# Layer norms of a two-layer transformer: normalising moved to ScalarE as scale and shift, with statistics by pairs and a later root

**Profiler page.** How to read it: one execution, slowest core, us unless ns; L and a number is a source line. 1 busy time by engine, 2 the same in 40 slices (tenths; PEclk the granted TensorE clock), 3 DMA queues, 4 the chain that set the end, 5 groups by cost and what they waited for, 6 DMA issues and landing times.

```text
span 568.0 us, 9502 instructions
## 1 busy us (share of the span) xinstructions
PE 521.9 (92%) x3272; PEld 393.4 (69%) x3272; DVE 365.7 (64%) x963; ACT 332.3 (59%) x601; POOL 272.9 (48%) x287
## 2 busy tenths in 40 slices
PE   6889999999998898989999999798899998898996
PEld 6756665566543597878878888577577674577885
DVE  3787777876773468496486556966777776427242
ACT  4147777877686645635464444374577767665441
POOL 8176353343240256658957577332423223245473
PEclk9979999999999999989999999897999999999799
DMA  7200000000100022222332223000000000003122
GB/s 270 97 2 1 1 10 1 2 0 18 41 0 29 27 85 84 63 78 68 100 92 77 84 84 93 20 1 1 1 2 1 1 2 1 2 29 84 57 57 74
DMA packets 10414, 24.69 MB, mean 43 GB/s; under 512 B 1664, under 2 KB 3200, under 8 KB 10368
## 3 DMA queue, kind: packets, MB, share of 16 engines
q1 hardware_dynamic: 10368, 24.10, 13.7%
HBM read 23.04 MB, written 1.05 MB: 42 GB/s over the span
## 4 chain that ended last, share of the span: by engine, by line
PE 70%; DVE 16%; ACT 7%; issue 4%; POOL 2%; DMA 0%; DVEq 0%; ACTq 0%
PE psum L332 12%; PE psum L334 11%; PE psum L333 11%; PE psum L459 10%; PE psum L482 9%; PE psum L469 8%; PE psum L394 5%; DVE maxes L785 2%; DVE normed L720 2%; ACT probsT L1118 2%; PE psum L338 2%; DVE masked_scores L791 2%; DVE resid L987 2%; PE psum L630 1%; PE psum L446 1%
## 5 line engine op out<-in xcount | busy, mean ns | idle before, releaser
L1118 ACT ACTIVATE probsT<-psum 128x512 f32<-128x512 f32 (+3 forms) x256 | 128.7, 520 | 72.0 <-PE psum L469 70.1
L1296 POOL TENSOR_TENSOR we_lo<-stage_w,we_hi 128x768 fp32r<-128x768 f32 x46 | 85.5, 1859 | 86.8 <-ACT we_hi L1183 86.4
L459 PE MATMUL psum<-kT,qT 128*128 128x512 f32 (+3 forms) x256 | 108.5, 429 | 12.8 <-DVE maxes L791 5.4
L785 DVE TENSOR_REDUCE maxes<-psum 128x1 f32<-128x512 f32 x128 | 85.9, 686 | 31.7 <-PE psum L459 30.5
L469 PE MATMUL psum<-qT,kT 128*128 128x512 f32 (+3 forms) x256 | 96.8, 389 | 5.0 <-ACT probsT L1118 4.4
L459 PEld LDWEIGHTS psum<-kT,qT 128*128 128x128 f32 x256 | 50.1, 196 | 50.3 <-DVE maxes L785 24.3
L791 DVE CUSTOM_DVE_ANT_0 masked_scores<-psum,causal_mask 128x128 f32<-128x128 f32 (+3 forms) x128 | 60.8, 487 | 29.8 <-PE psum L459 29.0
L332 PE MATMUL psum<-xT_hi,we_hi 128*128 128x512 f32 x184 | 75.1, 408 | 0.0
L333 PE MATMUL psum<-xT_lo,we_hi 128*128 128x512 f32 x184 | 73.4, 399 | 0.0
L334 PE MATMUL psum<-xT_hi,we_lo 128*128 128x512 f32 x184 | 73.4, 399 | 0.0
L469 PEld LDWEIGHTS psum<-qT,kT 128*128 128x128 f32 x256 | 49.3, 194 | 27.8 <-ACT probsT L1118 14.1
(11 more groups left out here) (142 smaller groups left out, 1042.7 us busy)
## 6 DMA issues: line engine op xcount, KB each, us to landing
stage_w<-in_stream_w SPq DMA_DIRECT2D x46, 384.0 KB, 3.0
stage_qkv<-in_wqkv SPq DMA_DIRECT2D x2, 768.0 KB, 6.6
resid<-in_x SPq DMA_DIRECT2D x2, 512.0 KB, 5.6
out<-resid SPq DMA_DIRECT2D x8, 128.0 KB, 2.0
b_qkv<-in_bqkv SPq DMA_DIRECT2D x2, 384.0 KB, 5.5
stage_wo<-in_wo SPq DMA_DIRECT2D x2, 256.0 KB, 6.7
b_o<-in_bo SPq DMA_DIRECT2D x2, 128.0 KB, 5.7
rope_tables<-in_rope SPq DMA_DIRECT2D x1, 256.0 KB, 8.3
```

The lines of the kernel that those rows point to most:

```text
L459: mm = pe.matmul(PS[:, BANK_S1[u % 2], 0:keys], QT[g % 2][:, h // 2, qt * P:(qt + 1) * P], KT[g % 2][:, h, 0:keys], start=True, stop=True)
L785: dve.tensor_reduce(MX[g % 2][:, h, qt:qt + 1], PS[:, BANK_S1[u % 2], 0:keys], AX.X, ALU.max).then_inc(s1_reduced, 1)
L1118: act.activation(PT[:, u % NRING, q0:SEQ], PS[:, BANK_S2[u % 2], q0:SEQ], ACT.Exp, scale=SCALE).then_inc(exp_done, 1)
L1296: pool.tensor_tensor(WE[n % WRING][1][:, :], stage_w[n % 2][:, :], WE[n % WRING][0][:, :].bitcast(F32), ALU.subtract).then_inc(we_lo, 1)
```

**Old kernel.**

| what | value |
|---|---|
| time, median of 3 runs | 567.06 us (566.84 to 569.15) |
| profiled execution, its own time | 569.68 us |
| its span in the trace | 568.0 us |
| mean granted TensorE clock | 0.965 |
| TensorE busy | 521.9 us (92%) |
| VectorE busy | 365.7 us (64%) |
| ScalarE busy | 332.3 us (59%) |
| GpSimd busy | 272.9 us (48%) |
| chain that ended last | PE 70%, DVE 16%, ACT 7%, issue 4%, POOL 2% |

**Task.**

```python
def _layernorm(x, axis=-1, eps=1e-05):
    m = jnp.mean(x, axis=axis, keepdims=True)
    v = jnp.var(x, axis=axis, keepdims=True)
    return (x - m) / jnp.sqrt(v + eps)

x = x + _L0_attn_ref(_layernorm(x), ...)   # 16 heads of 16, rotary positions, full softmax
x = x + _L0_ffn_ref(_layernorm(x), ...)    # 16 experts, top 4 of 2 groups, one shared expert
x = x + _L1_attn_ref(_layernorm(x), ...)   # 16 heads of 16, causal softmax
x = x + _L1_ffn_ref(_layernorm(x), ...)    # gated, 704 inner features
```

**Patch.** Seven of the eight norms are now normalised by ScalarE, as x times rstd plus a shift, where VectorE makes the shift, -mean times rstd, right behind the reciprocal. Only the norm (1, 0) stays on GpSimd. In the second halves of layers 1 and 3 and in the norm (2, 0) the statistics are taken by pairs of tiles, and the root comes one unit later than the variances; in ScalarE's program it stands between the SiLU and the weight split of that unit, and the normalising behind the unit's copy of the hidden values. In the attention steps VectorE's reciprocal comes one place later, and ScalarE normalises one tile in each of four places.

```diff
--- before.py
+++ after.py
@@ -97,6 +97,18 @@
     return ((T0, T2), (1, 6))[half][c]
 
 
+
+ROOT_IN = {3: (1, 1), MOE_UNITS + 3: (2, 0), FFN_FROM + 3: (3, 1)}
+
+
+POOL_NORM = (1, 0)
+
+
+def norms_on_act(l, half):
+
+    return 2 * l + half + 1 - ((l, half) > POOL_NORM)
+
+
 def project_bank(g, unit):
     return T0 if unit == 0 else T1 if g % GROUPS == 0 else T2
 
@@ -145,6 +157,7 @@
         VE = sb("var_eps", [P, TILES])
         SD = sb("std", [P, TILES])
         RSTD = sb("rstd", [P, TILES])
+        SHIFT = sb("shift", [P, TILES])
 
         stage_w = [sb(f"stage_w{s}", [P, WCOLS]) for s in range(2)]
         WE = [[sb(f"we_{n}{s}", [P, WCOLS], F32R) for n in ("hi", "lo")] for s in range(WRING)]
@@ -340,7 +353,10 @@
                 mm.then_inc(xT_ready, 1)
 
             def norm_to_features(l, half, c):
-                pe.wait_ge(normed if l % 2 == half else normed_pool, l + 1)
+                if (l, half) == POOL_NORM:
+                    pe.wait_ge(normed_pool, 1)
+                else:
+                    pe.wait_ge(normed, norms_on_act(l, half))
                 to_features(half, c, norm_bank(l, half, c))
 
             def context_to_features(layer, half, c):
@@ -712,14 +728,9 @@
 
                 tiles = slice(TPB * half, TPB * (half + 1))
                 dve.wait_ge(std_ready, 2 * l + half + 1)
-                dve.reciprocal(RSTD[:, tiles], SD[:, tiles]).then_inc(rstd_ready, 1)
-
-            def normalise(l, half):
-                dve.wait_ge(rstd_ready, 2 * l + half + 1)
-                for t in tiles_of(half):
-                    ins = dve.tensor_scalar(XN[:, t, :], X[:, t, :], MV[:, t, 0:1], RSTD[:, t:t + 1],
-                                            ALU.subtract, ALU.mult)
-                ins.then_inc(normed, 1)
+                step(dve.reciprocal(RSTD[:, tiles], SD[:, tiles]))
+                dve.scalar_tensor_tensor(SHIFT[:, tiles], MV[:, tiles, 0], -1.0, RSTD[:, tiles], ALU.mult,
+                                         ALU.mult).then_inc(rstd_ready, 1)
 
             def take_lo(n, half, c, bank):
                 dve.wait_ge(xT_hi_done, n + 1)
@@ -823,6 +834,7 @@
                         statistics(TPB + u - 6)
                     if layer and c == -1 and u == 10:
                         variances(1)
+                    if layer and c == -1 and u == 11:
                         root(2, 1)
                     if has_b and u == 3:
                         take_qT(m + 1, 1)
@@ -844,6 +856,7 @@
                         statistics(u)
                     if c == 6 and u == 4:
                         variances(0)
+                    if c == 6 and u == 5:
                         root(2 * layer + 1, 0)
                     if c == 6 and u in (12, 14):
                         norm_lo(2 * layer + 1, 0, u // 14)
@@ -878,7 +891,7 @@
                     dve.tensor_tensor(X[:, t, :], PS[:, bank, j * DM:(j + 1) * DM], X[:, t, :],
                                       ALU.add).then_inc(resid_done, 1)
 
-            def second_batch_chain(layer, k, norm_at, last):
+            def second_batch_chain(layer, k, last):
                 if k == 0:
                     normalise_context(GROUPS * layer + GROUPS - 1)
                 if k == 1:
@@ -886,14 +899,12 @@
                 if k == 2:
                     for pair in range(2):
                         residual(layer, 1, pair)
-                if k == norm_at - 1:
-                    dve.wait_ge(resid_done, TILES * (layer + 1))
-                    for t in tiles_of(1):
-                        statistics(t)
+                        dve.wait_ge(resid_done, TILES * layer + TPB + 2 * pair + 2)
+                        for j in range(2):
+                            statistics(TPB + 2 * pair + j)
                     variances(1)
+                if k == 3:
                     root(2 * layer + 1, 1)
-                if k == norm_at:
-                    normalise(2 * layer + 1, 1)
                 if k == last:
                     for c in range(CH):
                         norm_lo(2 * layer + 1, 1, c)
@@ -1007,9 +1018,7 @@
             for t in tiles_of(0):
                 statistics(t)
             variances(0)
-            dve.wait_ge(std_ready, 1)
-            dve.reciprocal(RSTD[:, 0:TPB], SD[:, 0:TPB]).then_inc(rstd_ready, 1)
-            normalise(0, 0)
+            root(0, 0)
             dve.wait_ge(wsplit_hi, 1)
             (first_hi, first_lo), first = weight_piece(0)
             dve.tensor_tensor(first_lo, first, first_hi.bitcast(F32), ALU.subtract).then_inc(wfirst_lo, 1)
@@ -1033,19 +1042,20 @@
                 hidden(n)
                 if n >= 2:
                     add_down(n - 2)
-                second_batch_chain(0, n, 4, 6)
+                second_batch_chain(0, n, 6)
                 if n == 10:
                     router_groups(1)
                 if n == 11:
                     router_weights(1)
+                if n == 18:
+                    dve.wait_ge(y_added, TPB * MOE_UNITS)
+                if n in (18, 19):
+                    for j in range(2):
+                        statistics(2 * (n - 18) + j)
                 if n == 19:
-                    dve.wait_ge(y_added, TPB * MOE_UNITS)
-                    for t in tiles_of(0):
-                        statistics(t)
                     variances(0)
+                if n == 20:
                     root(2, 0)
-                if n == 20:
-                    normalise(2, 0)
                 if n == 22:
                     for c in range(CH):
                         norm_lo(2, 0, c)
@@ -1057,7 +1067,7 @@
                 attention_step(1, c)
             for n in range(FFN_FROM, UNITS):
                 hidden(n)
-                second_batch_chain(1, n - FFN_FROM, 3, 4)
+                second_batch_chain(1, n - FFN_FROM, 4)
                 if n == FFN_FROM + FFN_CHUNKS + 1:
                     finish(0)
             finish(1)
@@ -1069,6 +1079,15 @@
                 tiles = slice(TPB * half, TPB * (half + 1))
                 act.wait_ge(var_ready, 2 * l + half + 1)
                 act.activation(SD[:, tiles], VE[:, tiles], ACT.Sqrt).then_inc(std_ready, 1)
+
+            def normalise(l, half, tiles=None):
+
+                act.wait_ge(rstd_ready, 2 * l + half + 1)
+                for t in tiles or tiles_of(half):
+                    ins = act.activation(XN[:, t, :], X[:, t, :], ACT.Identity, bias=SHIFT[:, t:t + 1],
+                                         scale=RSTD[:, t:t + 1])
+                    if t % TPB == TPB - 1:
+                        ins.then_inc(normed, 1)
 
             def take_hi(n, half, c, bank):
                 act.wait_ge(xT_ready, n + 1)
@@ -1147,6 +1166,10 @@
                         root(2 * layer + 1, 0)
                     if layer and c == -1 and u == 10:
                         root(2, 1)
+                    if c == -1 and u in (12, 13, 14, 15):
+                        normalise(2 * layer, 1, (TPB + u - 12,))
+                    if layer and c == 6 and u in (6, 7, 8, 9):
+                        normalise(3, 0, (u - 6,))
                     if c == 6 and u in (11, 13):
                         norm_hi(2 * layer + 1, 0, u // 13)
                     if c == 7 and u == 10:
@@ -1207,9 +1230,13 @@
 
             def unit(n):
                 silu(n)
+                if n in ROOT_IN:
+                    root(*ROOT_IN[n])
                 if n + 2 < UNITS:
                     split_expert(n + 2)
                 hidden_hi(n)
+                if n in ROOT_IN:
+                    normalise(*ROOT_IN[n])
 
             def second_batch_chain(layer, k, last):
                 if k == 1:
@@ -1223,6 +1250,7 @@
             act.copy(ident_r[:, :], ident[:, :]).then_inc(ident_r_ready, 1)
             act.activation(SD[:, TPB:], ident[:, 0:TPB], ACT.Sqrt)
             root(0, 0)
+            normalise(0, 0)
             split_weights(0)
             split_weights(1)
             for c in range(CH):
@@ -1241,10 +1269,6 @@
             for n in range(FFN_FROM):
                 unit(n)
                 second_batch_chain(0, n, 6)
-                if n == 3:
-                    root(1, 1)
-                if n == 19:
-                    root(2, 0)
                 if n == 8:
                     take_logits_t(1)
                 if n == 9:
@@ -1267,8 +1291,6 @@
             take_output(2 * GROUPS - 1)
             for n in range(FFN_FROM, UNITS):
                 unit(n)
-                if n == FFN_FROM + 2:
-                    root(3, 1)
                 second_batch_chain(1, n - FFN_FROM, 4)
 
 
@@ -1302,8 +1324,6 @@
                     stack_values(m + 1)
                 if layer and in_layer(c, 0):
                     mask_probs(m, 0)
-                    if c == 6:
-                        normalise(2 * layer + 1, 0)
                     mask_probs(m, 1)
                 if in_layer(c, 2):
                     if layer == 0:
@@ -1313,9 +1333,7 @@
                     mask_probs(m, 2)
```

(9 more changed lines are left out.)

**Estimate beforehand.** TensorE was taken to bound the stages where the change acts, except where VectorE holds it up. The terms -2.6 - 4.3 + 1.3 + 0.7 - 0.7 sum to -5.6 us, giving 561.5 us, range 557 to 566.5.

**Outcome.** About level: a run takes 0.49% more time than it did.

The changed kernel takes 570.97 us (median of 17 executions, 568.19 to 573.82). The kernel before took 568.34 us (median of 17, 566.74 to 570.55) beside it. The ratio is 1.0049, with a 95% interval of 1.0029 to 1.0069: slower by half a per cent.

What follows compares the result with a forecast made beforehand.

Steps and rivals of the forecast that it cites:

- The mixture: 2.6 us of the 3.6 us of waits would go: Both mixture norms: TensorE's waits of 1.9 and 1.7 us for VectorE's accumulation shrink by 2.6 us, the next gate coming late.
- ScalarE's tile would take about 0.40 us: Normalising on ScalarE: about 0.40 us for each of four tiles, estimated from a 128x256 exponential.
- The opening would cost 1.3 us: Program start: the weight conversion of 1.57 us, formerly beside the norm, now stands behind it on ScalarE, +1.3 us.
- The second attention would cost 0.7 us: Second attention: four tiles, 1.6 us, come between ScalarE's exponentials just after two table loads, +0.7 us given some slack.
- a freer GpSimd would give 0.7 us back: GpSimd, freed of three norms, starts the next groups earlier, -0.7 us.
- The last stage would give 4.3 us, of 6.3 us at stake: Last stage: 2.9 us waiting for normalised tiles plus 3.4 us of full-speed work behind it are at stake; 4.3 counted.
- The new wait of 2 us that was kept in hand: Last stage: ScalarE's load of 4.2 us delays its copies of the transposed norm, so 2 us are kept as a wait.

**Why the prediction was wrong, and where the time went.**

The forecast was 5.6 us less. The changed kernel is slower by 0.49% (0.29 to 0.69%), some 2.8 us. The main cause is the place that the new work got in ScalarE's program. ScalarE works its program in order, and in the mixture the normalising stands ahead of the next unit's SiLU, for which VectorE and through it TensorE wait: with only this normalising moved one unit later, the kernel took 5.9 us less than the changed kernel. In the opening and in the second attention the traces show the work ahead of something that TensorE waits for too, but there no run moved it. Timed alone on the kernel before, the first norm on ScalarE cost 1.8 us (ratio 1.0031), the norm in the second attention 3.4 us (1.0059) and the two norms in the mixture 2.2 us (1.0039). The norm in the last stage alone gained 5.4 us (0.9905). The four together come to +0.34%, and the whole change measured +0.49%, inside the uncertainty of such a sum. The two norms that were not timed alone, those of the second sequence at the start of each attention, show no change of their own in the lengths of the stretches that could be put down to them.

Against the forecast the mixture came out 4.8 us worse (2.2 us more, where 2.6 us less was counted), the second attention 3.4 us worse (where its 0.7 us and the 0.7 us hoped for from GpSimd cancelled), the opening 0.5 us worse and the last stage 1.1 us better. That is 7.6 of the 8.4 us between forecast and measurement.

Point by point:

- *The mixture: 2.6 us of the 3.6 us of waits would go.* This step failed, and it is the largest miss. The forecast saw that VectorE's normalising delayed the accumulation and took it away, allowing about 1 us for a late SiLU. But the accumulation also queues on VectorE behind the next unit's hidden product, and that needs the SiLU. In the changed kernel VectorE, where it had normalised for 4.06 us, sat idle for 4.05 us until the SiLU came. The SiLU stood behind a wait for the shift (1.46 us), four tiles (2.08 us) and a table load (1.28 us), and TensorE waited 2.0 us at each norm, where it had waited 1.9 and 1.7 us. Both table loads of such a unit were in the kernel before as well (208.66 and 211.74 us), so only the tiles and the wait for the shift were new. At full clock TensorE's stretches of work around the two norms stayed as long as before (23.9 us against 24.0, and 33.8 less 1.7 for a fall of the clock to 0.50 against 32.05). The loss beyond the missing gain is such falls: in the three traces with the waits of 2.0 us, four of six have a fall of 3.4 us right behind them, and in the four traces with the old waits of 1.7 us none of eight. At 1.7 us each that makes an estimate of 2.3 us for the two norms, near the 2.2 us that the part cost alone. Why the falls follow the new waits and not the old ones is not shown. Moving only the normalising behind the next unit's SiLU and hidden copy took both waits away, and the whole kernel went from a ratio of 1.0049 to 0.9945, 5.9 us, which turns the loss into a gain of 3.1 us. (Undoing the opening and the second attention turns it into a gain as well, 0.9964; all of it together was not timed.) So the idea of freeing VectorE was sound, and the place in ScalarE's program lost it.

- *ScalarE's tile would take about 0.40 us.* It was sized from an exponential of 128x256 out of PSUM. The four tiles took 2.08 us, 0.52 each, and one alone 0.59 us; unlike the exponential, each reads a scale and a bias column. The Trainium skill, "ScalarE: Activation LUTs", section "What ACT_TABLE_LOAD costs", gives 186 ns + 0.833 ns per column, and 93 ns more for each [128, 1] pointer operand; that is an estimate of 585 ns for 256 columns with two of them, and the trace agrees with a median of 590 ns.

- *The shift was not priced at all.* VectorE's 128x4 instruction took 0.16 us in the opening and 1.77 us in the mixture, where it began 0.09 us behind a weight split of GpSimd (215.13 us, 1.84 us long) and ended with it. The Trainium skill, "SBUF — State Buffer", section "Who interferes with whom", says that a VectorE instruction with two SBUF inputs contends with a GpSimd instruction that reads SBUF; the trace agrees, with 1.77 us for a 128x4 operand. With the normalising one unit later the 1.77 us stayed and cost TensorE nothing.

- *The opening would cost 1.3 us.* Right in kind and nearly in size: from the square root to the first projection it took 6.08 us instead of 4.59, and the part alone measured 1.8 us more. Of the 1.5 us, 0.9 comes from the normalising itself (begun 0.2 us later behind the shift, and 2.07 us long instead of VectorE's 1.38, so that TensorE's transposes start at 11.68 us instead of 10.79), and the rest from the copy of the transposed norm, which now stands behind the weight conversion.

- *The second attention would cost 0.7 us, and a freer GpSimd would give 0.7 us back.* This step failed too: the first is too small and the second did not come. TensorE waited 0.8 to 1.0 us for the normalised tiles, a wait that the kernel before has not. The reciprocal one place later only exchanged a wait for VectorE (2.2 to 1.1 us) against one for ScalarE's exponentials (1.2 to 2.3 us), because the two table loads of 1.28 us hold the exponentials anyway; with the exchange kept and the tiles back on GpSimd, TensorE's stretch of work there was as long as before (31.8 us against 31.9). With this part alone the kernel was 3.4 us slower, of which its trace shows 0.6 us at full clock and 1.7 us of a second fall of the clock. With only the last stage's norm changed that fall came as well, so it isn't shown to belong to the tiles, and the rest of the 3.4 us stays open. GpSimd's 15 us of freed time shortened no stretch that the traces show.

- *The last stage would give 4.3 us, of 6.3 us at stake.* Right: the wait of 2.9 us went, TensorE ran there at clock 1.00 instead of 0.50, and the stretch shrank by 5.45 us. The new wait of 2 us that was kept in hand did not come. But 3.4 us of the prize was a fall of the clock, and such a credit is not certain from one execution. The wait of 2.8 us was still there with only the first norm changed, with only the mixture's norms and with only that of the second attention; behind it the clock stayed at 1.00 in the first and was at 0.50 for 3.4 us in the other two, where the kernel before had 6.8 us.

The clock also took part in the outcome. In the changed kernel's 17 executions the mean granted clock was 0.962, against 0.966 over 44 of the kernel before, which ran beside the experiments. Time times (1 - clock), which is what the falls can take away at most, is 21.8 us against 19.1 us on average, and these 2.7 us are about the whole loss. In the profiled pair the falls moved: one of 6.8 us in the last steps of the first attention came new (+2.95 us), where the program's waits had hardly changed (the faster kernel with the normalising one unit later has the same fall), and in the second attention's first steps there was less of it (-2.55 us). Outside the mixture, whether the new waits bring the added falls or only the shift in time does, these runs do not settle; single executions of the changed kernel ranged over 5.6 us.

**What to carry to other kernels.**

When work moves to an engine that runs in order, ask what stands next in that engine's program and who waits for it; a free share of 40% says nothing on that. Put slow work that has to wait for another engine behind the next short step that another engine needs: here that order alone was worth 5.9 us. Time the parts of a change one by one, because here one real gain of 5.4 us was hidden under three losses, and keep a fall of the clock behind a wait out of the sure part of a sum.

**What the runs showed of the hardware.**

A 128x4 instruction of VectorE, the norm's shift, took 1.77 us in all eight mixture norms of four traces, each time begun about 0.1 us behind a weight split of GpSimd of 1.84 us, and 0.16 us in every other norm. The same wait of TensorE of 2.8 to 2.9 us was followed by 6.8 us at a granted clock of 0.50 in one execution, by 3.4 us in two and by none in a fourth. ScalarE's normalising of a 128x256 tile with scale and bias columns took 0.59 us, where VectorE's took 0.40 us undisturbed and up to 1.95 us beside GpSimd.
